# First expansion of a graph kernel: the repeated dst row kept and loaded as bytes, in four buffers

**Profiler page.** The page is one execution under the profiler, slowest core; times in us unless marked ns, Lnnn a source line. Parts: engine busy times, 40 slices in busy tenths (PEclk is TensorE's granted clock), DMA queues, the critical chain, the costliest instruction groups (busy, mean ns, idle before and its releaser), DMA issues.

```text
span 9220.7 us, 312542 instructions
## 1 busy us (share of the span) xinstructions
PE 5361.0 (58%) x115811; PEld 4787.9 (52%) x116055; DVE 7122.7 (77%) x11472; ACT 5380.2 (58%) x12309; POOL 3512.2 (38%) x2802
## 2 busy tenths in 40 slices
PE   3430006777769988888988944435554444554443
PEld 2330006676757777777777743335543334553333
DVE  6689943333349999999999977779987778997777
ACT  4540031111138888888888877765556665556665
POOL 4420043555523333333333356650016662005665
PEclk8555557677777788878778755555555555555555
DMA  3000006777753333333333322245652225663223
GB/s 42 13 16 0 0 18 215 244 244 246 246 170 103 106 102 104 105 102 105 104 103 106 98 60 61 61 48 171 177 152 59 59 58 106 177 178 84 58 59 50
DMA packets 524396, 971.25 MB, mean 105 GB/s; under 512 B 134852, under 2 KB 349060, under 8 KB 507156
## 3 DMA queue, kind: packets, MB, share of 16 engines
q1 hardware_dynamic: 376532, 717.71, 24.1%
q0 software_dynamic: 127872, 252.39, 12.6%
q10 hardware_dynamic: 19904, 0.13, 0.2%
HBM read 684.63 MB, written 285.30 MB: 105 GB/s over the span
## 4 chain that ended last, share of the span: by engine, by line
DVE 32%; issue 24%; PE 21%; DVEq 8%; DMA 6%; ACTq 3%; ACT 3%; another core or an unknown queue 1%; POOL 1%; SPq 0%; POOLq 0%
PE ps L1082 10%; PE ps L976 9%; DVEq L1556 5%; DMA val_rows<-val_out 5%; DVE lane_hotb L1552 3%; DVE acc L1561 3%; ACTq L871 3%; DVE keys L1309 2%; DVE keys L1310 2%; DVE whole L1645 2%; DVE mirr L1649 2%; DVE low L1652 2%; DVE prod L1613 2%; DVE lane_hot L1552 1%
## 5 line engine op out<-in xcount | busy, mean ns | idle before, releaser
L1552 DVE TENSOR_TENSOR lane_hotb<-rel_all,iota_b 128x1024 bf16<-128x1024 bf16 (+1 forms) x2196 | 1607.7, 732 | 551.1 <-issue 488.8
L1082 PE MATMUL ps<-got,lane_hotb 128*128 128x48 bf16 x23424 | 1067.2, 215 | 1425.0 <-DVE lane_hotb L1552 998.4
L560 POOL DMA_INDIRECT got<-val_rows,dst_idx x976 | 1099.0, 1126 | 1900.8 <-DMA val_rows<-val_out 1367.0
L1082 PEld LDWEIGHTS ps<-got,lane_hotb 128*128 128x128 bf16 x23424 | 973.4, 118 | 1518.8 <-DVE acc L1561 1419.7
L560 POOL DMA_INDIRECT xs_buf<-xd_rows,src_idx x488 | 871.3, 1786 | 1816.7 <-DVE mirr L1649 1668.4
L1756 DVE TENSOR_SCALAR wide_hotb<-sw_inb,slot_id 128x2048 bf16<-128x2048 uint8 x976 | 1192.0, 1282 | 66.4 <-DMA sw_inb<-src_byte 59.0
L976 PE MATMUL ps<-row_tab,dst_hot 128*128 128x32 bf16 x31488 | 930.3, 183 | 309.1 <-issue 287.0
L976 PEld LDWEIGHTS ps<-row_tab,dst_hot 128*128 128x128 bf16 x31488 | 867.7, 101 | 372.0 <-issue 367.1
L1116 PE MATMUL ps<-wide_tabb,wide_hotb 128*128 128x48 bf16 x15616 | 711.7, 215 | 567.0 <-DVE wide_hotb L1756 319.7
L1505 DVE TENSOR_SCALAR dst_hot<-dw_in,slot_id 128x5248 bf16<-128x5248 bf16 x256 | 395.0, 1585 | 830.6 <-DMA dw_in<-dst_wide 777.2
L839 ACT ACTIVATE lane_hotb<-apartb,ones 128x768 bf16<-128x768 bf16 x732 | 684.3, 935 | 537.3 <-PE ps L1082 507.6
(11 more groups left out here) (359 smaller groups left out, 10112.5 us busy)
## 6 DMA issues: line engine op xcount, KB each, us to landing
dw_in<-dst_wide SPq DMA_DIRECT2D x128, 1312.0 KB
xd_rows<-xd_out SPq DMA_DIRECT2D x128, 984.0 KB
sw_in<-src_wide SPq DMA_DIRECT2D x244, 512.0 KB, 4.3
sw_inb<-src_byte SPq DMA_DIRECT2D x488, 256.0 KB, 3.8
val_rows<-val_out SPq DMA_DIRECT2D x488, 192.0 KB, 2.6
msg_rows<-msg_out SPq DMA_DIRECT2D x244, 200.0 KB, 2.3
got<-val_rows,dst_idx POOLq DMA_INDIRECT x976
src_key<-chunk_keys,src_idx POOLq DMA_INDIRECT x488
```

The source lines that it names most:

```text
L560: return pool.indirect_dma_start(out=into, out_offset=None, in_=table, in_offset=bass.IndirectOffsetOnAxis(index, 0))
L1082: last = mm(ps_sum[q % 2 * 2 + h][:, half * 3 * D:(half + 1) * 3 * D], lane_hot2[s][:, h * CH + t, half * P:(half + 1) * P], got[q % 4][:, ...
L1552: return v.tensor_tensor(to.rearrange("p t (j k) -> p t j k", k=2), rel.unsqueeze(2).to_broadcast(shape), iota_b[:, :].rearrange("p (j k) ...
```

**Starting point.**

| | before |
|---|---|
| median of the runs | 9243.23 us |
| profiled execution, its own time | 9222.44 us |
| its span | 9220.7 us |
| busy in the span | TensorE matmul 5361.0 us (58%), VectorE 7122.7 us (77%), ScalarE 5380.2 us (58%), GpSimd 3512.2 us (38%) |
| 2000 to 2200 us, in the first expansion | TensorE 150.53 us, VectorE 61.65 us, ScalarE 32.69 us, GpSimd 104.94 us; DMA share 0.68, 236 GB/s |
| 2610 to 2620 us | TensorE 7.99 us (279 matmuls), GpSimd 4.92 us; DMA share 0.88, 315 GB/s |
| 2620 to 2630 us | TensorE 9.37 us (376 matmuls), GpSimd none; DMA share 0.89, 287 GB/s |

**Reference program.**

```python
# x: 12500 x 16, src and dst: 400000 edges (sorted by dst)
# layer 0, the sheaf layer: every edge needs the rows of both of its ends
xs, xd = x[src], x[dst]
F_s = householder(reflection(xs, xd)); F_d = householder(reflection(xd, xs))
L_sd = -einsum('eki,ekj->eij', F_s, F_d)
out = x - scatter_add(src, msg_s) - scatter_add(dst, msg_d)
x = layernorm(x + relu(out))
# layer 1, two graph convolutions: h = tanh(segment_sum((h @ W)[row] * norm, col) + b)
x = layernorm(x + gcn(gcn(x)))
```

**Change tried.** The row of dst is stored as uint8 in place of bf16, so a repeated load is 5248 bytes per partition in place of 10496. There are four load buffers, with a semaphore each, in place of two: the load of row r+4 is issued when VectorE has finished row r. The loops of SyncE and VectorE handle four rows per turn in place of two. `dst_hot` stays bf16 in two buffers; TensorE, ScalarE and GpSimd run the same program.

```diff
-        dst_wide = dram("dst_wide", [P, WID], BF16)
+        dst_wide = dram("dst_wide", [P, WID], U8)
...
-        dst_perm = sb("dst_perm", [P, COLS, P], BF16, of=pb)
+        dst_perm = sb("dst_perm", [P, COLS, P], U8, of=pb)
...
-        dw_in = [sb(f"dw_in{e}", [P, WID], BF16, of=pc) for e in range(2)]
+        dw_in = [sb(f"dw_in{k}", [P, WID], U8, of=pc) for k in range(4)]
...
-            for e in range(2):
-                load_wide(e, e)
-            with sp.Fori(0, P // 2 - 1) as i:
-                for e in range(2):
-                    sp.wait_ge(dhot_ready, i * 2 + (e + 1))
-                    load_wide(i * 2 + (e + 2), e)
-                    store_row(i, e)
+            def load_wide(i, k):
+                sp.dma_start(dw_in[k][:, :],
+                             dst_wide_v[bass.ds((i * 4 + k) * WID, WID)].partition_broadcast(P)).then_inc(dw_got[k], 16)
...
+            for k in range(4):
+                load_wide(0, k)
+            with sp.Fori(0, P // 4 - 1) as i:
+                for k in range(4):
+                    sp.wait_ge(dhot_ready, i * 4 + (k + 1))
+                    load_wide(i + 1, k)
+                    store_row(i, k)
...
-            def row_hots(i, e, warm=True):
-                dve.wait_ge(dw_got[e], i * 16 + 16)
+            def row_hots(i, k, warm=True):
+                dve.wait_ge(dw_got[k], i * 16 + 16)
                 if warm:
-                    dve.wait_ge(rowx_ready, i * 2 + (e - 1))
+                    dve.wait_ge(rowx_ready, i * 4 + (k - 1))
                 for half in range(2):
-                    last = v.tensor_scalar(dst_hot[e][:, half, :], dw_in[e][:, :], slot_id[:, half:half + 1], None, ALU.is_equal)
+                    last = v.tensor_scalar(dst_hot[k % 2][:, half, :], dw_in[k][:, :], slot_id[:, half:half + 1], None, ALU.is_equal)
                 last.then_inc(dhot_ready, 1)
```

More of the change, by code:

```diff
@@ L357, in gnn_kernel @@
         xd_stored = [sem(f"xd_stored{e}") for e in range(2)]
-        dw_got = [sem(f"dw_got{e}") for e in range(2)]
+        dw_got = [sem(f"dw_got{k}") for k in range(4)]
         keys_got = sem("keys_got")
@@ L455, in _, with store_row @@
             sp.wait_ge(at_ready, 1)
[L457 to L463, removed]
-            for e in range(2):
-                load_wide(e, e)
-            with sp.Fori(0, P // 2 - 1) as i:
-                for e in range(2):
-                    sp.wait_ge(dhot_ready, i * 2 + (e + 1))
-                    load_wide(i * 2 + (e + 2), e)
-                    store_row(i, e)
-            for e in range(2):
-                store_row(P // 2 - 1, e)
+            def load_wide(i, k):
+                sp.dma_start(dw_in[k][:, :],
+                             dst_wide_v[bass.ds((i * 4 + k) * WID, WID)].partition_broadcast(P)).then_inc(dw_got[k], 16)
+            def store_row(i, k):
+                sp.wait_ge(rowx_copied, i * 4 + (k + 1))
+                sp.dma_start(xd_v[:, bass.ds(i * 4 + k, 1), :],
+                             xd_out[k % 2][:, :, :].rearrange("p t c -> p (t c)").unsqueeze(1)).then_inc(xd_stored[k % 2], 16)
+            for k in range(4):
[5 more added lines that the diff above has]
+                    store_row(i, k)
+            for k in range(4):
+                store_row(P // 4 - 1, k)
             sp.wait_ge(turn_copied, 1)
@@ L1498, in _ @@
             v.memset(xd_out[1][:, :, :], 0.0).then_inc(xd_cleared, 1)
-            def row_hots(i, e, warm=True):
-                dve.wait_ge(dw_got[e], i * 16 + 16)
+            def row_hots(i, k, warm=True):
+                dve.wait_ge(dw_got[k], i * 16 + 16)
                 if warm:
-                    dve.wait_ge(rowx_ready, i * 2 + (e - 1))
+                    dve.wait_ge(rowx_ready, i * 4 + (k - 1))
                 for half in range(2):
-                    last = v.tensor_scalar(dst_hot[e][:, half, :], dw_in[e][:, :], slot_id[:, half:half + 1], None, ALU.is_equal)
+                    last = v.tensor_scalar(dst_hot[k % 2][:, half, :], dw_in[k][:, :], slot_id[:, half:half + 1], None, ALU.is_equal)
                 last.then_inc(dhot_ready, 1)
[L1508 to L1512, removed]
+            for k in range(4):
+                row_hots(0, k, warm=k >= 2)
+            with dve.Fori(1, P // 4) as i:
+                for k in range(4):
+                    row_hots(i, k)
             dve.wait_ge(rowx_ready, P)
```

**Predicted.** TensorE was taken to bound the first expansion at 9.6 us a row; between no gain and 340 us (floor 6.8 us a row), 1.2 us a row or about 150 us was expected: 9090 us, range 8950 to 9235.

**Outcome.** New time over old: 1.0017, so close to no change.

| | before | after |
|---|---|---|
| median of 42 runs each | 9224.9 us | 9244.47 us |
| ratio to before, 95% interval | | 1.0017 [1.001, 1.0023] |
| profiled execution | 9222.44 us | 9248.73 us |
| first expansion, first compare to the memset of `rel_all` behind it | 1412.62 to 2648.27, 1235.7 us | 1407.19 to 2676.29, 1269.1 us |

The account below looks back on a forecast made before the run.

Parts of the forecast that it names:

- The step that failed: First expansion: TensorE's gaps come from starved instruction supply; half the load saves 1.2 us a row, about 150 us.
- the slower case: First expansion: four queued loads keep DMA fuller, gaps grow 0.5 us a row, about 9305 us; slower by over 0.3%: 0.08.
- the compare fits: First expansion: VectorE's compare from bytes takes 6.6 us a row in place of 3.2, still under TensorE's 9.6 us row.
- the floor of 6.8 us a row: First expansion: VectorE's slower compare limits a row to about 6.8 us, so at most 340 us can be gained.
- Removing that wait alone brings nothing: First expansion: VectorE's 583.9 us of waiting for `dw_in` are slack, so ending them gains nothing.

**Why the prediction was wrong.**

**The main cause.** TensorE's gaps in the first expansion come from GpSimd's gathers of `src_key`, and hardly from the loads that the change halves. With the 488 gathers left out, the kernel before takes 8895.35 us in place of 9196.78 (ratio 0.9667), and the kernel after takes 8786.78 us (ratio 0.9549); the gaps are gone in both, even at 338 GB/s. So the change does bring 109 us where there are no gathers, for there the loads are the bound of the kernel before (DMA share 0.94, 6.97 us a row). With the gathers a row takes 9.65 us, the loads are hidden behind it, and halving them brings nothing (ratio 1.0017, by which it is 16 us more). By the stage alone: without gathers it takes 911.8 us (1452.83 to 2364.64) before and 825.7 us after, a gain of 86 us; the gathers add 324 us before and 443 us after, 119 us more; the difference, 33 us, is the 1269.1 less 1235.7 us measured. The 119 us are not all a dearer gather: before, the time they cost covers what would otherwise be waiting for loads (TensorE waits 59.8 us in 700 for its one-hots without gathers, 3.4 us in 900 with them).

**The step that failed** is the one that took the gaps for instruction supply, starved while gathers, repeated loads and stores share the DMA engines, and priced half the load at 1.2 us a row, 150 us in all. The loads were not the cause. With the load halved and the compare and buffers left as they were, the kernel was slower (9268.09 us against 9196.78, ratio 1.0069), and a row took 10.18 us, before 9.65. In the kernel after there are 18 us in which TensorE does 33 matmuls while the DMA engines are at a share of 0.07. The evidence was in the rows that I had read: the run of 451 matmuls without a gap stood at a DMA share of 0.89, and began when the gathers had ended. I named both, and priced the loads. No run shows that the supply of instructions is what the gathers hold up: the queue for instructions moved 3 packets in 900 us, before and after. The Trainium skill (Runtime: NRT & Kernel Launch, Instruction fetch mechanics) says that a sequencer fetches its instructions over a DMA queue of its own, in blocks; by that a starved fetch would show as packets of that queue, and here there are next to none.

**The gaps grew, as in the slower case, but by another way.** The prediction had a case of 9305 us, in which four loads queued ahead keep the DMA engines fuller and the gaps grow by 0.5 us a row. They grew by 0.57 us a row (2.35 to 2.92), but the DMA share fell from 0.71 to 0.50, so fuller engines are not the reason. A row grew by 0.37 us in all, and the kernel by 20 us and not by 64.

**Right in itself, but not enough: the compare fits.** I estimated 6.6 us a row for VectorE from bytes and called it slack under TensorE's row. It measured 5.82 us (2951 ns a piece without gathers, 2965 with them, against 1585 from bf16), and without gathers TensorE idled only 5.6 us in 700, at 6.28 us a row. That VectorE would not bound the stage was right; the floor of 6.8 us a row, built on the 6.6, was too high.

**Missed: what a longer compare does to the third engine.** A gather that comes while VectorE compares doesn't run beside it but behind it: 5.42 us in place of 0.95, as long as the compare of 5.82 us lasts. Gathers had a mean of 1272 ns before and 1983 ns after. The Trainium skill (SBUF — State Buffer, Who interferes with whom) says that `tensor_scalar` can enter two-port modes, and that VectorE then holds the port pair that GpSimd needs until the instruction ends. The trace agrees that the gather waits, and shows more: it waits through both pieces of the compare, one behind the other. So GpSimd falls behind (it waited 472.5 us for work before, and is mostly behind after), and makes up its arrears in unbroken trains when the compare is over. In the train shown TensorE all but stops, VectorE then waits for TensorE's row, and so no compare comes to hold GpSimd back until the arrears are gone; one row took 27.6 us that way (from the compare at 2600.37 to that at 2628.00). Eleven rows of the kernel after had eight or more gathers free of a compare and took 26.62 us on average; before there were two such rows, and 114 of the 127 counted had one to three. That the longer compare bunches the gathers is thus shown; that the bunching makes the stage longer is not, for 60 rows of the kernel after had no free gather and took only 6.48 us.

**How much a gather costs depends on where it falls.** With every second gather left out, the kernel after took 8915.15 us, a ratio of 0.9685 to the kernel before. All gathers take it from 0.9549 to 1.0017, so that half of them left out brought back 71% of their cost (0.0332 of 0.0468). Of the 244 gathers left only 70 ran free of a compare, where 323 of 488 did; the stage was 105 us over its length without gathers, and 443 us with all. In the kernel after a free gather costs 1.37 us by its row lengths, one behind a compare 0.16 us.

**The load had been off the path, as predicted.** "Removing that wait alone brings nothing" held: VectorE's waiting for the load, 583.9 us in 900, went to none, and the time rose by 0.17%; with the load halved and the compare left as it was, the wait fell to 15.5 us in 700, and the time rose too. Part of that wait had been TensorE's own row: SyncE's queue, which issues the loads, first stores the row before, and stood 782.7 us of the 900 waiting for ScalarE's copy of it. With bytes and only two buffers the ratio to before was 1.0035 [1.0022, 1.0049], with four 1.0017 [1.001, 1.0023].

**Open.** By what way a gather stops TensorE is not settled. Memsets on GpSimd, one every 1.03 us, left TensorE's last row without a gap (246 matmuls in 6.32 us), and in 700 us of memsets that alternated with compares TensorE waited only for the one-hots. So it seems to be the gather's DMA work and not GpSimd's being busy; but only that one row stood beside memsets that ran freely. Whether it is the writing of the descriptors, their number or the small transfers was not tried. Nor is it shown why a free gather costs less before (0.90 us over the stage without gathers, 1.14 over the pace of TensorE alone) than after (1.37), which is what makes the change slower although fewer gathers run free (323, before 359). The longer trains don't explain it: in rows with 14.8 free gathers each cost 1.36 us, in rows with 1 to 3 it is 1.35 us.

**What to carry to other kernels.**

When the critical engine idles without a cause that the profile names, set its gaps against the time of every other engine before giving them a price: the stretch where one suspect is absent and the other at its height (here gathers ended, DMA share 0.89) decides between them for nothing. And ask of a slower instruction not only whether its own engine has room, but which engine it holds up: a compare of twice the length fitted VectorE's slack and made GpSimd late. The move that the runs point to is to look after the gathers (fewer of them beside the matmuls, or placed under the compares); halving the load paid only with all of them gone.

**What the runs showed that I had not expected.**

- Indirect gathers of GpSimd (1.55 MB of the 221.48 MB moved in 900 us of the kernel before) take TensorE from 246 matmuls in 6.3 us to 33 in 18 us, where they run in a train at 1.25 us each. The Trainium skill (SBUF — State Buffer, Who interferes with whom) says that TensorE waits for no other engine at the buffer's ports; the traces don't contradict that of the ports, but TensorE is not undisturbed.
- TensorE's granted clock follows the gaps: from 1500 to 2200 us it is 0.72 on average with gathers before the change and 0.76 after it, 0.95 and 1.00 without gathers. So the engine was moving between its two levels, 1.2 and 2.4 GHz, in the first two and stayed at the upper one in the last.
- Memsets on GpSimd and compares from bytes on VectorE slow each other to 3578 and 3714 ns, from 1.03 us and 2951 ns alone.
- With no gathers beside them, repeated loads and stores together reached 338 GB/s at a share of 0.94.
